# A graph-transformer layer on one core: layer-norm gains moved out of the weights, keys' softmax with a running maximum, edge sets moved later

**Trace summary.** The page is one execution under the profiler, slowest core; times in us unless marked ns, Lnnn a source line. Parts: engine busy times, 40 slices in busy tenths (PEclk is TensorE's granted clock), DMA queues, the critical chain, the costliest instruction groups (busy, mean ns, idle before and its releaser), DMA issues.

```text
span 2054.8 us, 23842 instructions
## 1 busy us (share of the span) xinstructions
PE 1724.0 (84%) x7224; PEld 1307.5 (64%) x7224; DVE 1124.7 (55%) x3113; ACT 557.9 (27%) x1311; POOL 967.2 (47%) x977
## 2 busy tenths in 40 slices
PE   0377879999887999997788999996879999777877
PEld 0255667777675777776666777775757777633356
DVE  7798443545432366675444666656355554556532
ACT  0023313333241332321212323231321122054502
POOL 2587777777777414444314333335054444323212
PEclk9988879999987999999979999998899999889969
DMA  4010000000100101123102111113021112400001
GB/s 160 7 56 2 12 2 2 2 2 3 46 22 2 39 16 60 59 62 117 61 23 62 55 47 51 48 54 128 1 72 55 57 57 68 60 1 0 0 5 58
DMA packets 47417, 84.04 MB, mean 41 GB/s; under 512 B 20662, under 2 KB 31050, under 8 KB 46218
## 3 DMA queue, kind: packets, MB, share of 16 engines
q0 software_dynamic: 32656, 56.25, 9.9%
q1 hardware_dynamic: 14650, 26.42, 3.7%
HBM read 74.54 MB, written 8.07 MB: 40 GB/s over the span
## 4 chain that ended last, share of the span: by engine, by line
PE 67%; DVE 19%; issue 6%; ACT 5%; DVEq 1%; POOL 1%; DMA 0%; SPq 0%; ACTq 0%; POOLq 0%
PE P L889 16%; PE P L875 16%; PE P L901 7%; PE P L719 6%; PE P L755 4%; PE P L823 4%; DVE AGG L1394 3%; PE P L693 3%; PE P L1050 2%; DVE ST L1208 2%; ACT UT L1161 2%; DVE XH L1236 2%; ACT QS L1124 1%; PE P L815 1%; PE P L948 1%
## 5 line engine op out<-in xcount | busy, mean ns | idle before, releaser
L622 POOL DMA_INDIRECT MSG<-support_rows,REC x416 | 407.7, 980 | 671.4 <-PE P L901 563.6
L606 POOL DMA_INDIRECT edge_records<-REC x392 | 393.0, 1003 | 124.2 <-issue 123.3
L875 PE MATMUL P<-big,W 128*128 128x250 f32 (+1 forms) x1280 | 353.8, 433 | 0.1
L889 PE MATMUL P<-W,UT 128*125 128x256 f32 x1600 | 353.3, 380 | 0.7 <-DVE X L1252 0.6
L889 PEld LDWEIGHTS P<-W,UT 128*125 128x125 f32 x1600 | 300.6, 188 | 48.2 <-issue 3.3
L875 PEld LDWEIGHTS P<-big,W 128*128 128x128 f32 x1280 | 236.4, 192 | 103.8 <-issue 5.8
L1394 DVE TENSOR_TENSOR AGG<-P,AGG 125x256 f32 x416 | 176.1, 423 | 210.9 <-PE P L901 117.6
L901 PE MATMUL P<-MSG,HOT 128*125 128x256 f32 x832 | 210.9, 399 | 49.6 <-DVE AGG L1394 44.3
L1138 ACT ACTIVATE UT<-P,B 128x375 f32<-128x375 f32 (+1 forms) x320 | 166.8, 521 | 302.8 <-PE P L875 302.7
L901 PEld LDWEIGHTS P<-MSG,HOT 128*125 128x125 f32 x832 | 162.1, 197 | 87.7 <-issue 51.8
L1252 DVE TENSOR_TENSOR X<-P,X 125x512 f32<-125x512 f32 (+1 forms) x120 | 71.0, 600 | 178.9 <-PE P L889 142.3
(11 more groups left out here) (224 smaller groups left out, 2141.8 us busy)
## 6 DMA issues: line engine op xcount, KB each, us to landing
W<-in_w SPq DMA_DIRECT2D x8, 1024.0 KB
MSG<-support_rows,REC POOLq DMA_INDIRECT x416, 2.8
edge_records<-REC POOLq DMA_INDIRECT x392, 2.1
AGG<-in_x SPq DMA_DIRECT2D x1, 3125.0 KB
support_rows<-QZ SPq DMA_DIRECT2D x5, 625.0 KB
out<-X SPq DMA_DIRECT2D x5, 625.0 KB
WVO<-in_w_vo SPq DMA_DIRECT2D x4, 512.0 KB
WQK<-in_w_qk SPq DMA_DIRECT2D x4, 512.0 KB, 3.7
```

Source lines behind the costliest of these rows:

```text
L606: pool.indirect_dma_start(rec_d, bass.IndirectOffsetOnAxis(ap=REC0[:, e, 3:4].bitcast(I32), axis=0), REC0[:, e, :], None).then_inc(sent[i] ...
L622: pool.indirect_dma_start(MSG[:, n % UNIT, :], None, sup_d, bass.IndirectOffsetOnAxis(ap=REC3[:, n, 0:1].bitcast(I32), axis=0)).then_inc(s ...
L875: mm = pe.matmul(WIDE[j % 2][:, 0:tiles * T], W1[:, k, j * 128:(j + 1) * 128], KX[:, k, span(g * GW + off * T, tiles * T)], start=(k == 0) ...
L889: mm = pe.matmul(pair_bank(f"down{h}", n)[0:T, i * D:(i + 1) * D], UT[h][:, j, at], W2[:, j, :], start=(j == 0), stop=(j == FB - 1))
```

**Timings so far.**

- median of 3 runs: 2049.51 us (2046.7 to 2051.12)
- the profiled execution: time, span: 2056.74 us, 2054.8 us
- PE busy: 1724.0 us (84%), 7224 matmuls
- VectorE (DVE) busy: 1124.7 us (55%)
- ScalarE (ACT) busy: 557.9 us (27%)
- GpSimd (POOL) busy: 967.2 us (47%)
- chain that ended last: PE 67%, DVE 19%, issue 6%, ACT 5%
- granted PE clock, mean: 0.921 of full speed

**Reference program.**

```python
def _linear_attn(x, Wq, Wk, Wv, Wo, bo):
    q = softmax(split(x @ Wq) * scale, axis=-1)      # over the 32 features of a head
    k = softmax(split(x @ Wk) * scale, axis=-2)      # over all 3125 nodes
    v = split(x @ Wv)
    context = einsum('bhnd,bhne->bhde', k, v)
    return merge(einsum('bhnd,bhde->bhne', q, context)) @ Wo + bo

def _mix_ref(x, ...):                                # DEPTH = 4, HEADS = 8, FF = 1024
    for i in range(DEPTH):
        h = layernorm(x) * ln1_g[i] + ln1_b[i]
        x = x + _linear_attn(h, Wq[i], Wk[i], Wv[i], Wo[i], bo[i])
        h = layernorm(x) * ln2_g[i] + ln2_b[i]
        x = x + (gelu(h @ W1[i] + b1[i]) @ W2[i] + b2[i])
    return x

xn = layernorm(x)                                    # no gain and bias
x = x + segment_sum((xn @ gnn_W)[dst] * edge_weight, src) + _mix_ref(xn)
return x + slice_attention(layernorm(x))             # 8 heads, 64 slices each
```

**Modification.** The list of stages is made anew. The parts of it that the prediction speaks of:

```diff
-HEAD_E = [0, 0, 4, 4]
-TURN_E = [[0] * NG, [0, 0, 8, 8, 8], [6] * NG, [6] * NG]
-TAIL_E = [0, 6, 6, 0]
+HEAD_E = [0, 0, 6, 6]
+TURN_E = [[0] * NG, [0, 0, 0, 8, 8], [8, 8, 8, 8, 8], [8, 6, 6, 6, 2]]
+TAIL_E = [0, 4, 4, 0]
...
     def turn(l, g, sets):
...
         if back:
+            stage["kmax"](g - 1)
             stage["soften"]()
...
+        if back:
+            stage["context"](l + 1, g - 1)
         stage["down"](g, 1)
...
-        for g in range(0, NG - 1):
-            stage["context"](g)
-        stage["soften"]()
-        stage["prep_biases"](l)
-        stage["turn_q"](NG - 1)
-        stage["context"](NG - 1)
-        stage["prep_m"]()
-        if more:
-            stage["spread_b"](l + 1)
-        stage["fold"]()
-        stage["fetch_q"](0)
-        if more:
-            stage["prep_qk"](l + 1)
...
+    for l in range(LAYERS):
+        more = l + 1 < LAYERS
+        stage["fold"](l)
...
+            stage["keys"](NG - 1)
+            stage["kmax"](NG - 1)
             stage["queries"](NG - 1)
+            stage["context"](l + 1, NG - 1)
+            edges(TAIL_E[l] >= 4)
+            stage["soften"]()
+            stage["turn_q"](NG - 1)
```

Ahead of layer 0, the old list normalises the input (`calc_in`, `norm_in`, `support`) and then normalises the result again (`calc_a`, `norm_a`); the new one has one pass, with the scales of both norms from one set of moments:

```diff
-    stage["calc_in"](0)
-    for g in range(0, NG - 1):
-        stage["norm_in"](g)
-        stage["calc_in"](g + 1)
-        stage["support"](g)
...
+    stage["calc_0"](0)
+    stage["norm_0"](0)
+    stage["calc_0"](1)
+    for g in range(NG):
+        stage["keys"](g)
+        stage["queries"](g)
+        stage["kmax"](g)
+        stage["support"](g)
+        if g + 1 < NG:
+            stage["norm_0"](g + 1)
+        stage["soften"]()
+        if g + 2 < NG:
+            stage["calc_0"](g + 2)
+        stage["turn_q"](g)
+        stage["context"](0, g)
...
+            def calc_0(g):                           # VectorE
+                moments(g, AGG)
+                at = span(g * G, G)
+                v, y, z = NW[:, 0, :], NW[:, 1, :], NW[:, 2, :]
+                step(dve.tensor_scalar_add(v[:, 0:G], MV[:, :, 1], EPS))
+                step(dve.tensor_scalar(v[:, G:2 * G], MV[:, :, 1], 1.0 + EPS, EPS * EPS, ALU.mult, ALU.add))
+                inverse_root(v, y, z, RR[:, :, :].rearrange("p a g -> p (a g)"))
...
+            def calc_0(g):                           # ScalarE
+                act.wait_ge(sem["xa_ready"], c("xa_ready") + G)
+                for i in range(G):
+                    t = g * G + i
+                    act.activation(X[:, t, :], AGG[:, t, :], ACT.Identity, bias=NMR[:, t:t + 1], scale=RSTD[:, t:t + 1])
```

Gain and bias are now applied by ScalarE when it copies the transposed rows out of PSUM, once for each of the two halves of the features, where one copy took both:

```diff
-                    act.activation(out_(g, first, tiles), turned(TURN[n % 2], tiles), ACT.Copy).then_inc(sem["xt_done"], 1)
+            def affine(out_, bank, l, first, tiles, gain, bias):
+                for k in range(KC):
+                    ins = act.activation(out_[:, k, first * T:(first + tiles) * T], bank[:, k, :], ACT.Identity,
+                                         bias=column(l, bias, k), scale=column(l, gain, k))
+                ins.then_inc(sem["t_done"], 1)
```

The keys' exponentials use the maximum over the groups so far; the sum held in SBUF is scaled down when the maximum rises, and the context of a group is one accumulation in a row bank:

```diff
+            def kmax(g):                             # VectorE
+                p = g % 2
+                dve.wait_ge(sem["wide_done"], c("wide_done"))
+                step(dve.tensor_reduce(MX[:, :], KK[p], axis=AX_X, op=ALU.max))
+                if g == 0:
+                    dve.tensor_scalar(NM[:, p, :], MX[:, :], -QSCALE, None, ALU.mult).then_inc(sem["kmax_ready"], 1)
+                else:
+                    step(dve.scalar_tensor_tensor(NM[:, p, :], MX[:, :], -QSCALE, NM[:, 1 - p, :], ALU.mult, ALU.min))
+                    dve.tensor_tensor(DM[:, p, :], NM[:, p, :], NM[:, 1 - p, :], ALU.subtract).then_inc(sem["kmax_ready"], 1)
...
             def context(l, g):                       # VectorE
...
+                for k in range(KC):
+                    part = bank[:, k * D:(k + 1) * D]
+                    if g == 0:
+                        ins = dve.tensor_copy(GN[:, k, :], part)
+                    else:
+                        ins = dve.scalar_tensor_tensor(GN[:, k, :], GN[:, k, :], AL[:, p, k:k + 1], part, ALU.mult, ALU.add)
...
-                for i in range(G):
-                    t = span(g * G + i, 1)
-                    dve.tensor_scalar(XH[:, i, :], X[:, t, :].rearrange("p a d -> p (a d)"), RSTD[:, t], NMR[:, t],
-                                      ALU.mult, ALU.add).then_inc(sem["bxh_ready"], 1)
```

More of the change, by code:

```diff
@@ L1 @@
-from contextlib import ExitStack, contextmanager
+from contextlib import ExitStack
 import concourse.bass as bass
@@ L52 @@
 COUNTS = {
[L53 to L69, removed]
+    "calc_a": {"xa_ready": G},
+    "calc_c": {"xc_ready": G},
+    "norm_a": {"t_ready": NP, "t_done": NP},
+    "norm_c": {"t_ready": NP, "t_done": NP},
+    "support": {"row_ready": NP, "sup_done": NP, "sup_stored": 16},
+    "keys": {"wide_ready": 2 * KC, "wide_done": 2 * KC},
+    "kmax": {"kmax_ready": 1},
+    "queries": {"row_ready": NP, "row_done": NP, "qz_ready": 1},
+    "soften": {"qe_ready": 1, "qn_ready": 1},
+    "turn_q": {"t_ready": NP, "t_done": NP},
+    "context": {"kexp": 1, "t_ready": G, "t_done": G, "row_ready": 1, "row_done": 1},
+    "fold": {"gn_ready": 1, "gt_ready": 1, "gs_ready": 1, "cm_ready": 1, "cm_done": 1, "m_ready": 1, "ms_done": 1},
     "attend": {"row_ready": NP, "row_done": NP},
@@ L106, in over @@
             for sem, n in COUNTS[stage].items():
[L107 to L132, removed]
+                self.at[sem] += n
 def wait(eng, sem, value):
-    if not isinstance(value, int) or value > 1:
+    if value > 0:
         eng.wait_ge(sem, value)
@@ L144, in apart @@
     eng.sem_inc(sem, 1)
[L147 to L153, removed]
@@ L168, in layers, with edges, turn @@
-def layers(eng, c, stage):
+    return {**idle, "up": lambda l, g, part: c.over(f"up{part}"), "down": lambda g, h: c.over(f"down{h}"),
+            "edges": lambda p: c.over(f"edges{p}"), "sorted": lambda: None, "calc_0": lambda g: c.over("calc_a"),
+            "norm_0": lambda g: c.over("norm_a")}
+def layers(stage):
     half = [0]
-    def add_edges(sets):
-        if sets:
+    def edges(needed=True):
+        if needed:
             stage["edges"](half[0])
             half[0] = 1 - half[0]
-    def turn(g, front, back, sets):
-        def edges(least):
-            add_edges(sets >= least)
+    def turn(l, g, sets):
+        front, back = g < NG - 1, g > 0 and l < LAYERS - 1
@@ L182, in turn @@
         if back:
             stage["calc_a"](g - 1)
[L184 to L187, removed]
+        stage["up"](l, g, "0a")
+        edges(sets >= 1)
+        stage["up"](l, g, "0b")
+        edges(sets >= 2)
         if back:
-            stage["norm_a"](g - 1)
+            stage["norm_a"](l + 1, g - 1)
             stage["keys"](g - 1)
-            edges(8)
+            edges(sets >= 7)
             stage["queries"](g - 1)
-        edges(1)
@@ L194, in turn @@
-        stage["up"](g, "1")
+        else:
+            edges(sets >= 7)
+        edges(sets >= 3)
+        stage["up"](l, g, "1")
+        if not front and l < LAYERS - 1:
+            stage["load_1"](l + 1)
         if back:
+            stage["kmax"](g - 1)
             stage["soften"]()
-        if front:
-            stage["fetch_q"](g + 1)
-        edges(1)
+        edges(sets >= 4)
         stage["down"](g, 0)
[L201 to L207, removed]
@@ L208, in turn @@
-        stage["down"](g, 1)
-        edges(1)
+        edges(sets >= 5)
         if back:
@@ L212, in turn @@
         if front:
[L213 to L234 removed]
+            stage["attend"](g + 1)
+            edges(sets >= 8)
+            stage["calc_c"](g + 1)
+        else:
+            edges(sets >= 8)
+        if back:
+            stage["context"](l + 1, g - 1)
+        stage["down"](g, 1)
+        edges(sets >= 6)
+        if front:
+            stage["norm_c"](l, g + 1)
+    stage["load_qk"](0)
+    stage["load_vo"](0)
+    stage["load_1"](0)
+    stage["load_2"](0)
+    stage["calc_0"](0)
[8 more added lines that the diff above has]
+            stage["norm_0"](g + 1)
+        stage["soften"]()
+        if g + 2 < NG:
[5 more added lines that the diff above has]
+        stage["fold"](l)
+        if more:
+            stage["load_vo"](l + 1)
+            stage["load_qk"](l + 1)
+        edges(HEAD_E[l] >= 1)
+        edges(HEAD_E[l] >= 2)
         if l == 0:
@@ L237, in layer @@
         stage["attend"](0)
-        add_edges(HEAD_E[l] >= 4)
+        edges(HEAD_E[l] >= 3)
         stage["calc_c"](0)
-        add_edges(HEAD_E[l] >= 2)
-        stage["norm_c"](0)
+        edges(HEAD_E[l] >= 4)
+        edges(HEAD_E[l] >= 5)
+        edges(HEAD_E[l] >= 6)
+        stage["norm_c"](l, 0)
         for g in range(NG):
-            if l == 1 and g == 2:
+            if l == 1 and g == FIRST_EDGES:
                 stage["edges_first"]()
-            turn(g, g < NG - 1, g > 0 and more, sets[g])
+            turn(l, g, TURN_E[l][g])
@@ L272, in layers @@
[L272 to L277, removed]
-        stage["soften"]()
```

(207 more changed lines are left out.)

650 lines of the change are left out of this document (271 added, 379 removed).

**Effect.** Change in run time: +0.63%.

The changed kernel takes 2062.7 us (median of 6 runs, 2058.51 to 2065.45); the kernel before takes 2049.64 us (6 runs, 2045.99 to 2052.81). The ratio is 1.0063, with a 95% interval of 1.0047 to 1.0079: slower by 0.6%. The profiled executions stand at 2061.2 us and 2054.8 us of span. They differ by 6.4 us and the medians by 13.1, because the profiled execution of before (2056.74 us) lies 7.1 us above its median. A balance drawn from the two traces is therefore good to about 7 us.

The account below looks back on a forecast made before the run. PE was taken to bound the turns, a chain hopping between engines the layer changes. Savings of 36 us there, about 25 ahead of layer 0 and 5 to 10 at the end were summed to about 70: 1980 us, between 1925 and 2030.

Parts of the forecast that it names:

- the first product of `up` (the first up) would come 25 us sooner: Ahead of layer 0: less DVE work and contexts moved to where PE waits bring the first up about 25 us sooner.
- PE and chain then need some 33 us a group: Ahead of layer 0, after the change: PE and the chain between engines take some 33 us for each group.
- The contexts in the turns: Four contexts per layer change come back in turns where PE is full, at about 6 us each: 24 us.
- The layer changes: Each of the three stretches between layers shrinks by 35 us; net of contexts returning in turns, some 12 us, 36 in all.
- 16 us of bias products and scalings: In each layer change, bias products, weight scalings and openings of the sums go, saving some 16 us.
- four contexts at 9.5 us: Four of five contexts leave each layer change, saving some 9.5 us each.
- 2 and 10 us of new work: Layer changes: the fold gains a transpose and copy, some 2 us; the last group's context exposes some 10 us more chain.
- by the chain's spacing: Layer changes: the basis given for some 9.5 us per context, the distance between contexts in the chain of the kernel before.
- the way to the other side: In the turns: contexts wait on ACT's split copies and DVE, 10 us more lost per turn, gathers starve: 2070 us; slower 0.12.
- Moving edge sets changes their place, not their number, and should cost nothing: Edge sets moved between layer changes and turns: same number of sets, so no cost.
- The end: After the last layer: without the copies, some 5 to 10 us are saved.

**Why the prediction was wrong.**

**The main cause of the slower kernel is the place of five ScalarE copies ahead of layer 0.** The prediction said that there, with less work for VectorE (DVE) and contexts moved into PE's idle time, the first product of `up` (the first up) would come 25 us sooner; it came 13.2 us later, at 322.4 us. The work did shrink as said (DVE from 162.25 to 98.94 us, PE from 171.28 to 146.70), but the step "PE and chain then need some 33 us a group" failed: the softmaxes of the first four groups' queries followed each other at 46.1, 44.3 and 44.2 us. The prediction counted the work of each engine and not the order of ScalarE's queue. In it the copies of the normalised input into X, for the group two further on, stand ahead of the copies that empty the banks of the turned queries. ScalarE waited 13.01, 11.06 and 10.82 us for VectorE's statistics and rows of that later group, while the turned queries lay ready and PE stood still: three such waits, 27.8 us of PE's time. With these copies alone moved behind the context, the waits were gone, the groups followed at 36.6, 36.7, 35.8 and 32.6 us, the first up started at 293.05 us and the kernel took 2027.62 us, 35 us less than the changed kernel's 2062.7 and 1.2% less than the kernel before (ratio 0.9884, interval 0.9855 to 0.9912). So the sign of the result hangs on this order. It isn't the whole miss: 2027.62 us is still 48 above the 1980 forecast, and most of that lies in the turns. The Trainium skill, page "TensorE: Matmul & The Clock Gate", section "Architectural detail: the array is 16× 32×32, not 1× 128×128", says that ScalarE's and VectorE's queues are strict first in, first out; the trace agrees, with ScalarE idle for 13.01 us ahead of the blocked copies, while the first four tiles of queries had been turned by 116.4 us and their copies, next in the queue, began at 126.41 us.

**The contexts in the turns were forecast rightly, at about 6 us each.** With the twelve contexts of the first four groups left out of the turns, the turns of the first three layers were 75.4 us shorter: 6.3 us each, where 72 us in all was forecast. The forecast gave no source for its 6 us.

**The layer changes shrank nearly as forecast, in part by luck.** 35 us each was forecast; 37.5, 33.8 and 24.1 us were measured, 95.4 in all against 105. The last two hold ten edge sets each. But the forecast's own terms don't make 35: 16 us of bias products and scalings and four contexts at 9.5 us, less 2 and 10 us of new work, are 42. And 9.5 us "by the chain's spacing" was misread. In the chain of before the second context's sums start 6.5 us ahead of the third's, and the fourth's, at 601.24 us, as much behind:

```profile
588.15 1.13 PE P L823 x4
...
594.70 1.13 PE P L823 x4
```

With 6.5 us a context the terms sum to 30 us, where 31.8 was measured on average.

**The rest of the turns was left out of the sum.** The turns of the first three layers grew by 104.0 us in all, 28.6 more than the contexts account for. Two costs make up most of that. The first was named only in the way to the other side, and not priced: gain and bias differ from one half of the features to the other, so that each copy of transposed rows became two. The groups of ScalarE in the turns of layer 0, before and after:

```profile
L1070 ACT ACTIVATE XT<-P 128x500 f32<-128x500 f32 x8 | 4.3, 586 | 0.0
```

```profile
L966 ACT ACTIVATE XT<-P,COLS 128x250 f32<-128x250 f32 x16 | 7.7, 559 | 0.0
```

One copy of 128 x 500 took 586 ns before; two of 128 x 250 take 559 ns each, and the chain shows 1.02 us for the pair. PE waited 9.2, 9.2 and 9.0 us for them in the turns of layers 0, 1 and 2, and 3.3 us in each for the copies before: 17.5 us more. With the contexts out, the turns of layer 0 were still 6.7 us longer than before. No kernel with undivided copies was run, so this price stands on the waits. The Trainium skill, page "ScalarE: Activation LUTs", section "What ACT_TABLE_LOAD costs", puts an activation with constant scale and bias at 186 ns and 0.833 ns an element, with some 93 ns for each operand read per partition: by that, an estimate of 603 ns for the one copy and 580 ns for each of the two, within 4% of the trace's 586 and 559.

The second cost is the edge sets. "Moving edge sets changes their place, not their number, and should cost nothing" was wrong in part. Layer 2 now has ten sets more in its turns and layer 1 eight fewer. Of the 28.6 us, 17.5 are the copies and 1.5 the first 64 products of `up` in layer 0, which took 19.87 us where 18.38; what remains is some 10 us, put down to the sets and not tried alone. But moving sets from the beginnings of layers 2 and 3 into turns doesn't pay either way. With six of them moved into the turns of layer 3 the two layer changes were 28.6 us shorter, and the turns of layers 2 and 3 27.5 us longer: the sets' products, waits for their gathers and additions, and slower first products of `up`, which then stand right behind an idle stretch of 8.58 us of PE. The time stayed as it was (2063.66 us), so the layer changes are no worse a place for them.

**The end gave more than forecast**, 16.3 us where 5 to 10 was said: some 14 us in the slice attention, whose loops are unrolled, and 3 in the output stage without GpSimd's copy. Which part of the edit gave it wasn't tried.

In sum: the misplaced copies 29 us up to the first up (measured by moving them), 9 us more of a chain ahead of layer 0 that I took for shorter than it is (36 us a group where 33), the contexts 3, the divided copies 17, the slower first products 2, the edge sets some 10 (what is left over), the layer changes 10, the turns of layer 3 1, less some 9 at the end. That is 72 of the 76 us between the forecast change of -70 us and the 6.4 us by which the profiled spans differ; the rest is rounding in the forecast, whose terms sum to some -66. The medians differ by 6.7 us more than the spans, about as much as the profiled execution of before lay above its median (7.1 us). The forecast "strongest way to the other side" looked for the loss in the turns. There 32 us were lost against the forecast; 38 us were lost ahead of them.

What stays open is the 31.4 us for which PE still waits, ahead of layer 0, for the softmax of the queries; it is the same with the copies moved, and what a shorter way through it would give wasn't tried.

**What to carry to other kernels.**

When stages are put in a new order that all engines follow, write down for each engine what its next instruction waits for, and look for an instruction that nobody needs yet standing ahead of one that another engine is waiting for; sums of busy time don't show it. Put a side product (here the copies into X) behind the work that frees a buffer, and give it an input that is long done. When an operation is made to depend on a value per partition, count how many instructions it becomes, since the fixed part of each is paid again by whoever waits for it. And take each term of a forecast from its row once more before adding up: a sum that comes close with a wrong term in it teaches the wrong price.

**What the runs showed of the hardware that I had not expected.**

The granted clock of PE, which is either 2.4 GHz (1.00) or 1.2 GHz, was lower on average where PE's work grew thinner: ahead of layer 0 it was 0.84 with PE busy for 171.28 of 234.2 us, and 0.78 with 146.70 of 247.4 us. With the copies into X moved it was 0.80, with 148.85 of 218.0 us. The first 64 products of `up` behind that stretch took 18.38 us before and 19.87 us after. With fewer edge sets in a layer change, PE idled for 8.58 us shortly before the first up; the clock over the next 20 us was 0.84 and 16 products of `up` took 8.10 us, where the changed kernel, with sets in between, had 1.00 and 5.32 us. An edge set showed two prices for the same instructions: 1.89 us of products when the gathers and the additions of its neighbours are done, and 4.0 us on average for the six that were added to fuller turns, slower first products of `up` included.
